# Four tiles instead of eight by the plain product in the second layer, with weight sums loaded one a tile

## The edit

PLAIN goes from 8 to 4. Weight sums 0 and 1 are loaded in plain tiles 1 and 2 (before: 1 and 3), behind the transpose of a tile's output; sum 2 is loaded at the end of tile 3 (before: tile 5), and the last one in the first pair as before. Sum 2 overwrites the place from which tiles 2 and 3 are read, so a wait for these stands ahead of it. The tile `inv_out` of one column moves behind `ring`, which so begins four bytes earlier; what follows the spacing keeps its place. The stores of the weight sums signal four semaphores, one for each group, and GpSimd waits group by group before it overwrites their source.

```diff
-PLAIN = 8
+PLAIN = 4
...
-        inv_out = sb("inv_out", [P, 1], F32)
         ones = sb("ones", [P, 1], F32)
 
         ring = sb("ring", [P, RING, D], F32)
-        sb("spacing", [P, SPACING], F32)
+        inv_out = sb("inv_out", [P, 1], F32)
+        sb("spacing", [P, SPACING - 1], F32)
...
+            sums_stored = [sem(f"sums_stored{k}") for k in range(KH)]
...
-                        sp.dma_start(t1_dram[i, s, :, k, :], part.bitcast(F32)).then_inc(split_stored, 16)
+                        sp.dma_start(t1_dram[i, s, :, k, :], part.bitcast(F32)).then_inc(sums_stored[k], 16)
...
-                sp.wait_ge(split_stored, staged)
+                sp.wait_ge(split_stored, 32 * tables)
+                for k in range(KH):
+                    sp.wait_ge(sums_stored[k], 128)
...
-                    if t in (1, 3):
-                        load_sums(t // 2)
-                    if t == 5:
-
-                        load_sums(2)
+                    if t in (1, 2):
+                        load_sums(t - 1)
                     if t >= 2:
                         store_out(t - 2)
                         load_x1(t)
+                    if t == 3:
+
+                        sp.wait_ge(lo_done[1], TILES + 4)
+                        sp.wait_ge(h1_ps, 1)
+                        load_sums(2)
...
-                    if n == tables:
-
-                        pool.wait_ge(split_stored, staged)
+                    if n >= tables and (n - tables) % 4 == 0 and (n - tables) // 4 < KH:
+
+                        pool.wait_ge(sums_stored[(n - tables) // 4], 128)
```

More of the change, by code:

```diff
@@ L304, in build @@
             sums_first = POOL_FIRST_TILE + -(-tables // POOL_PIECES_A_TILE)
-            sums = 4 * KH
-            staged = 32 * (tables + sums)
             def sum_step(t):
```

## The computation

```python
# first layer: x = x + ffn0(cond0(x)), a routed adapter layer, then
def _L1_cond_ref(x, adapter_ids, base_weight, base_bias, lora_A_w, lora_B_w):
    result = jnp.einsum('bsd,od->bso', x, base_weight) + base_bias
    A = lora_A_w[adapter_ids]
    Bw = lora_B_w[adapter_ids]
    h = jnp.einsum('bsd,brd->bsr', x, A)
    lora_out = jnp.einsum('bsr,bor->bso', h, Bw)
    return result + lora_out
...
def _L1_ffn_ref(inp, weight, bias, input_scale, weight_scale):
    x_q = (x * (1.0 / input_scale)).astype(FP8)
    w_q = (weight * (1.0 / weight_scale)).astype(FP8)
    acc = jnp.einsum('ni,io->no', x_q.astype(jnp.float32), w_q.astype(jnp.float32))
    return acc * (input_scale * weight_scale) + bias
...
x = x + _L1_ffn_ref(_L1_cond_ref(x, ...), ...)
```

## Where the time went without the edit

| what | before |
|---|---|
| median of 3 runs | 1915.52 us (1911.17 to 1918.42) |
| profiled execution | 1911.15 us, span 1909.1 us |
| PE busy | 1893.3 us (99% of the span) |
| DVE busy | 1443.4 us (76%) |
| ACT busy | 522.3 us (27%) |
| POOL busy | 292.0 us (15%) |
| chain that ended last | PE 93%, DVE 3%, SyncE's queue 2%, DMA 1% |

### One profiled run, no edit

The page is one execution under the profiler, slowest core; times in us unless marked ns, Lnnn a source line. Parts: engine busy times, 40 slices in busy tenths (PEclk is TensorE's granted clock), DMA queues, the critical chain, the costliest instruction groups (busy, mean ns, idle before and its releaser), DMA issues.

```text
span 1909.1 us, 35269 instructions
## 1 busy us (share of the span) xinstructions
PE 1893.3 (99%) x12184; PEld 1594.1 (83%) x12184; DVE 1443.4 (76%) x3565; ACT 522.3 (27%) x1210; POOL 292.0 (15%) x190
## 2 busy tenths in 40 slices
PE   8999999999999999999999999999999999999998
PEld 7999998999999999999987777777777777776775
DVE  8676667678777787876655578788788778778777
ACT  4111111111112211211112234334333333333332
POOL 2434556451111212111110000000000000000000
PEclk9999999999999999999999999999999999999999
DMA  7555555443333344433267665555555655655554
GB/s 230 177 182 177 174 167 162 144 142 118 119 113 110 109 124 117 124 109 101 90 190 231 195 190 172 179 151 172 178 161 159 179 157 164 180 173 148 181 155 123
DMA packets 215789, 297.32 MB, mean 156 GB/s; under 512 B 98534, under 2 KB 154856, under 8 KB 214892
## 3 DMA queue, kind: packets, MB, share of 16 engines
q1 hardware_dynamic: 215084, 295.06, 51.0%
q10 hardware_dynamic: 576, 0.80, 0.1%
HBM read 165.73 MB, written 113.25 MB: 146 GB/s over the span
## 4 chain that ended last, share of the span: by engine, by line
PE 93%; DVE 3%; SPq 2%; DMA 1%; issue 1%; ACT 0%; DVEq 0%
PE bank_g L1576 14%; PE bank_g L1577 13%; PE bank_g L1578 13%; PE bank_y L1686 11%; PE bank_g L1748 10%; PE bank_g L1750 9%; PE bank_g L1752 9%; PE bank_y L1557 3%; PE bank_g L1607 1%; PE bank_y L1668 1%; PE bank_g L1608 1%; PE bank_g L1606 1%; PE bank_g L1651 1%; PE bank_g L1650 1%; PE bank_g L1649 1%; PE bank_g L1720 1%
## 5 line engine op out<-in xcount | busy, mean ns | idle before, releaser
L1576 PE MATMUL bank_g<-w0h,st_h 128*128 128x384 f32 (+1 forms) x1536 | 521.4, 339 | 5.2 <-DVE ring L1313 2.8
L1577 PE MATMUL bank_g<-w0l,st_h 128*128 128x384 f32 (+1 forms) x1536 | 516.1, 336 | 0.0
L1578 PE MATMUL bank_g<-w0h,st_l 128*128 128x384 f32 (+1 forms) x1536 | 515.5, 336 | 0.0
L1576 PEld LDWEIGHTS bank_g<-w0h,st_h 128*128 128x128 f32 x1536 | 288.2, 188 | 20.6 <-issue 19.0
L1577 PEld LDWEIGHTS bank_g<-w0l,st_h 128*128 128x128 f32 x1536 | 288.4, 188 | 0.0
L1578 PEld LDWEIGHTS bank_g<-w0h,st_l 128*128 128x128 f32 x1536 | 288.2, 188 | 0.0
L844 POOL TENSOR_TENSOR ring<-ring,b_base_sb 128x1024 f32<-128x1024 f32 x63 | 151.1, 2410 | 494.4 <-PE bank_y L1557 457.0
L1686 PE MATMUL bank_y<-wq,rqt 128*128 128x512 bf16 x992 | 225.1, 380 | 0.9 <-DMA rqt<-rq 0.9
L1686 PEld LDWEIGHTS bank_y<-wq,rqt 128*128 128x128 bf16 x992 | 92.0, 98 | 119.5 <-issue 15.7
L1748 PE MATMUL bank_g<-w1h,st_h 128*128 128x512 f32 (+1 forms) x452 | 184.6, 408 | 0.0
L1752 PE MATMUL bank_g<-w1h,st_l 128*128 128x512 f32 (+1 forms) x452 | 177.9, 393 | 0.0
(11 more groups left out here) (144 smaller groups left out, 2796.6 us busy)
## 6 DMA issues: line engine op xcount, KB each, us to landing
ring<-x SPq DMA_DIRECT2D x64, 512.0 KB, 4.4
x_scratch<-ring SPq DMA_DIRECT2D x64, 512.0 KB, 2.6
x1t_scratch<-x_blocks SPq DMA_DIRECT2D x256, 128.0 KB, 2.5
ring<-x1t_scratch SPq DMA_DIRECT2D x62, 512.0 KB, 5.4
obuf<-x_scratch SPq DMA_DIRECT2D x62, 512.0 KB, 4.1
out<-obuf SPq DMA_DIRECT2D x62, 512.0 KB, 4.4
b_stack<-b_split SPq DMA_DIRECT2D x384, 64.0 KB, 2.4
raw<-w1t SPq DMA_DIRECT2D x32, 256.0 KB, 3.3
```

Source lines behind the costliest of these rows:

```text
L1576: pe.matmul(to, st_h[:, rows], w0h[:, cols], start=(k == 0), stop=False)
L1577: pe.matmul(to, st_h[:, rows], w0l[:, cols], start=False, stop=False)
L1578: last = pe.matmul(to, st_l[:, rows], w0h[:, cols], start=False, stop=(k == KC - 1))
```

## On the chip

New time over old: 0.9935, so faster.

The changed kernel took 1901.67 us (median of 5 runs, 1901.22 to 1902.04), the kernel before beside it 1914.79 us (5 runs, 1910.08 to 1918.42). The ratio is 0.9935 with a 95% interval of 0.9922 to 0.9948, so the change gains 0.65%, or some 12 to 13 us. Two things stand out: this is twice the 5.6 us of the sum, and the runs after lie within 0.8 us, where those before are spread over 8 us.

The account below looks back on a forecast made before the run. The prediction took TensorE to set the time in the second half of the run, so the matrix products left there count. It subtracted 5.6 us for 24 products from 1915.5 us, giving 1910 us, between 1902 and 1918.

Parts of the forecast that it names:

- The products: Second layer: four plain tiles become two pairs, removing 24 products of 512 columns at 0.2335 us each, 5.6 us less.
- The loads: Second layer: weight sums loaded in four turns in a row were expected to add at most 1 or 2 us of waiting.
- the rival that it gave: Transposes or adapter rows queue behind two sums in a row, TensorE waits 9 us twice: 1928 us; chance of slower 0.07.
- The ring's place: First layer: the ring's four-byte move touches nothing that TensorE waits for, so no gain.
- The grouped waits: First layer: waiting for stores group by group touches nothing that TensorE waits for, so no gain.

## Review

### Why the prediction was right on the second layer and wrong on the first

The forecast was 1910 us with a range from 1902 to 1918 us, and "within 0.5%" as the likeliest outcome, with 0.17 for more. The time was 1901.67 us, a third of a microsecond under the range, and 0.65% faster. That it lies so near the bound is luck: no term of the sum led that far down.

*The products.* The forecast removed 24 products of 512 columns at 0.2335 us each, 5.6 us, all of it on the path. The second layer shrank from 926.7 to 920.7 us in the profiles, and by 5.7 us in the trace of the kernel that changes only the number of plain tiles and the loads of the sums. This step held.

*The loads.* It expected at most 1 to 2 us of new waiting from weight sums loaded in four turns close together. The DMA share from 1040 to 1060 us rose from 0.62 to 0.95, but TensorE's one wait for a transpose only went from 0.9 to 1.3 us. This held, and the rival that it gave, twice 9 us behind two sums in a row, didn't come.

*The ring's place.* Moving it by four bytes was said to gain nothing, and moved alone it gave a ratio of 1.0002 (0.9992 to 1.0012).

*The grouped waits.* "In the first layer the grouped waits [...] touch nothing that TensorE waits for: no gain there." This is the step that failed. With the signals for each group of stores put alone into the kernel before, it took 1908.0 us beside 1913.16 us, and with them undone in the changed kernel 1905.29 us for 1901.67 us: 3.6 to 5.2 us of the gain. The wait was on GpSimd, which is busy for 15% of the span, and was taken to touch nothing on TensorE's path. But it decided when GpSimd's next work ran: the wait took 12.6 us with one signal for all stores and 9.5 us, for the input alone, with one for each group. The work so came beside VectorE's routing of a tile, whose small operations then took 2.44 us for 0.22 and 5.67 us for 2.38. TensorE had 2.9 us of idle time from 330 to 340 us before, and has none after. A TensorE that is busy for 99% of the span still has 1% that is not, and there a third or so of the gain lay; the first layer's stretches would have shown the idle time.

So the main cause of the outcome is two gains: 24 products less in the second layer (6.0 us between the profiles), and a stall of TensorE in the first layer that is gone, since GpSimd no longer waits for the last store and so no longer holds up VectorE's routing (3.3 us in the profiled execution before, and 3.6 to 5.2 us between medians). The median gained more than the profile showed, as the stall has a short and a long form, measured as the time lost over four tiles of the first layer: 2.5 and 3.3 us in two traces, 6.8 and 7.8 us in two others, all four of kernels with the wait for all stores. In the two with the long form TensorE's granted clock fell to 0.50.

Kernels with that wait ran over 5 to 8 us from the fastest to the slowest, the one with only the grouped signals over 2.5 us and the changed kernel over 0.8 us. The granted clock of each execution says that the long form has a part in this. In the two profiled executions with the long form its mean was 0.998 and 0.997, in the other profiled ones 0.999 or more. Of the 51 runs of kernels with the wait whose clock is on record, 16 have a mean of 0.998 or less, and in each set of runs these are the slowest. Of the 18 runs of kernels without it none is below 0.999. The rest of the spread stays open, as a profile shows one execution.

### What to carry to other kernels

A wait on an engine that is mostly idle still decides when its next work runs, and so what that work collides with; before a wait is taken to be off the path, read what runs on the other engines just behind its end. Where an engine is busy for 99% of the span, list the stretches in which the 1% lies, since each has a cause that may be a single semaphore. A semaphore that counts all transfers of a kind makes the first reader wait for the last transfer; one for each group that is reused together cost nothing here: put alone into the kernel before, it made it 5.2 us faster by the medians.

### What the runs showed of the hardware that was not expected

*VectorE is held up by GpSimd for a whole operation.* A scaling of 128 x 2 numbers on VectorE took 0.22 us by itself and 2.44 us when GpSimd's bias addition of 2.40 us ran beside it, in the traces of five kernels to within 0.02 us, and both ended together. A little later VectorE's twelve casts took 5.67 us for 2.38 us beside GpSimd's weight split, while four casts of the same kind on ScalarE, which began at the same time, took their usual 1.05 us. The Trainium skill, "SBUF — State Buffer", section "Who interferes with whom", says that VectorE, in the modes in which it uses both of its port pairs, shares one of them with GpSimd: the engine that issues first holds it for a whole instruction while the other is fully blocked. The traces agree on the hold, with 2.44 us beside 2.40 us. The scaling's record begins 0.02 us ahead of the bias addition's, at 321.07 us, and yet it was the one held up. But the scaling ahead of it on VectorE, itself held up behind GpSimd's split (0.75 us for 0.23 us), was over only at 321.16 us, when the bias addition had begun. So the start of a record doesn't tell which of the two was first.

*A short idle time costs more than itself.* With TensorE idle for 3.85 and 3.96 us the granted clock fell from 1.00 to 0.50 (2.4 to 1.2 GHz), and came back to 1.00 some 7 us later; waits of up to 1.5 us at the same place left it at 1.00. The stall then cost 6.8 and 7.8 us in place of 2.1 to 3.3 us. TensorE's waits themselves came to 4.0 and 4.6 us there, and to 1.6 to 2.9 us in the others, so 2.8 and 3.2 us went beyond the waits in place of 0.5 us. The Trainium skill, "TensorE: Matmul & The Clock Gate", Part 1, names 1.2 and 2.4 GHz as the gate's two states; the stretches at 0.50 and 1.00 agree.
